# MLP loop of a two-block transformer kernel: stationary tiles at other addresses, two small extra matmuls, and a wait between the third and the fourth ternary tile

## The edit

Three things are changed in the MLP phase. The low part of `hT` moves by 64 bytes, the high part of `uT` by 96 and its low part by 256 (the gaps after them are cut so that `x2T` stays where it was). In the loop, a matmul with 32 stationary columns and 64 moving columns, whose result nobody reads, is put after the first matmul of the third tile in `mlp_down`, and another in front of the second tile of `ffn_down`. Also in the loop, TensorE waits ahead of the fourth tile of `ffn_down` for the end of the last matmul of the third.

```diff
-            hT = [sb(ph, f"hT_{k}", [P, M, N], F32R) for k in "hl"]
+            hT_h = sb(ph, "hT_h", [P, M, N], F32R)
+            gap(ph, "gap_hT", 64)
+            hT = [hT_h, sb(ph, "hT_l", [P, M, N], F32R)]
             z_sb = sb(ph, "z_sb", [P, T, D])
 
             u_sb = sb(ph, "u_sb", [P, M, N])
-            gap(ph, "gap_uT", 64)
-            uT = [sb(ph, f"uT_{k}", [P, M, N], F32R) for k in "hl"]
+            gap(ph, "gap_uT", 96)
+            uT_h = sb(ph, "uT_h", [P, M, N], F32R)
+            gap(ph, "gap_uT_l", 160)
+            uT = [uT_h, sb(ph, "uT_l", [P, M, N], F32R)]
...
-            gap(ph, "gap_x2T", 448)
+            gap(ph, "gap_x2T", 192)
...
-        pool_levels, = sem("pool_levels")
+        pool_levels, third_mm = sem("pool_levels", "third_mm")
...
                     both(0)
+                    if not isinstance(j, int) and t == 2:
+                        nc.tensor.matmul(pT[0:GB, 0, 0:2 * GB], hT[1][:, 0, 0:GB], w2_hl[:, 0, 0:2 * GB], start=True, stop=True)
                     for m in range(M):
...
                 for t in tiles:
                     if t % 2 == 0:
                         pe.wait_ge(r2_done, T * (i + 1) + 3 + t // 2)
+                    if not isinstance(i, int) and t == 1:
+                        nc.tensor.matmul(pT[0:GB, 0, 0:2 * GB], uT[0][:, 0, 0:GB], fq2[:, 0, 0:2 * GB], start=True, stop=True)
+                    if not isinstance(i, int) and t == 3:
+                        pe.wait_ge(third_mm, i)
                     for a in range(2):
                         for m in range(M):
                             mm = product(pO[:, t // 2, t % 2 * D:(t % 2 + 1) * D], t, a, m)
+                    if not isinstance(i, int) and t == 2:
+                        mm.then_inc(third_mm, 1)
```

## What the kernel has to compute

```python
def attn_block(src, ...):                      # x is (16, 512, 256)
    x = src + linear_attention(layer_norm(src, g1, be1), ...)
    h = gelu(layer_norm(x, g2, be2) @ w1 + b1, approximate=False)   # 256 -> 1024
    return x + h @ w2 + b2                                          # 1024 -> 256

def ffn_block(x, W1, b1, W2, b2):
    Wq1, Wq2 = quantize(W1), quantize(W2)      # each entry -1, 0 or 1
    h = relu(einsum('bsd,fd->bsf', x, Wq1) + b1)
    return einsum('bsf,df->bsd', h, Wq2) + b2

x = layernorm(x + attn_block(x, ...))
x = layernorm(x + ffn_block(x, ...))
```

## Baseline

| | before |
|---|---|
| median of 3 runs | 870.05 us (867.91 to 870.79) |
| profiled execution: time / span | 868.91 us / 867.1 us |
| TensorE matmul busy | 849.0 us (98%), 5800 matmuls |
| TensorE weight load busy | 736.7 us (85%), 5800 loads |
| VectorE / ScalarE / GpSimd busy | 730.7 (84%) / 526.7 (61%) / 280.8 us (32%) |
| mean granted TensorE clock | 0.999 |
| chain that ended last: TensorE | 82% of the span |

### Profiler output for the unedited kernel

How to read it: one execution, slowest core, us unless ns; L and a number is a source line. 1 busy time by engine, 2 the same in 40 slices (tenths; PEclk the granted TensorE clock), 3 DMA queues, 4 the chain that set the end, 5 groups by cost and what they waited for, 6 DMA issues and landing times.

```text
span 867.1 us, 16920 instructions
## 1 busy us (share of the span) xinstructions
PE 849.0 (98%) x5800; PEld 736.7 (85%) x5800; DVE 730.7 (84%) x1765; ACT 526.7 (61%) x933; POOL 280.8 (32%) x286
## 2 busy tenths in 40 slices
PE   6999999999999999999999999999999999999997
PEld 4888888888888788988889898898988889888896
DVE  6889999999888997887878879788887878878776
ACT  3777756676665647484574846657475574845724
POOL 1032443434242515224043340424314152240421
PEclk9999999999999999999999999999999999999999
DMA  9134343443511222315232242322324223152201
GB/s 316 62 123 159 110 170 123 147 147 110 185 55 43 74 73 74 122 48 169 73 97 97 73 150 79 110 97 73 128 75 136 91 78 121 48 169 73 73 25 50
DMA packets 45690, 91.56 MB, mean 106 GB/s; under 512 B 4944, under 2 KB 29392, under 8 KB 45648
## 3 DMA queue, kind: packets, MB, share of 16 engines
q1 hardware_dynamic: 45232, 90.20, 30.3%
q10 hardware_dynamic: 416, 0.80, 0.3%
HBM read 52.71 MB, written 38.27 MB: 105 GB/s over the span
## 4 chain that ended last, share of the span: by engine, by line
PE 82%; DVE 9%; DMA 5%; ACT 2%; issue 1%; SPq 1%; POOLq 0%; POOL 0%; ACTq 0%; DVEq 0%
PE pH L1286 29%; PE pO L1475 13%; PE pO L1433 13%; PE pH L1455 13%; PE pO L1438 7%; DMA w_raw<-xhat_blocks 2%; DMA xhat_blocks<-w_raw 2%; PE pO L1286 2%; PE pT L1276 1%; PE pH L1352 1%; PE pT L1352 1%; DVE fq L953 1%; DVE w_raw L254 1%; DMA qkv_raw<-qkv_w_dram 1%; DVE x_sb L792 1%
## 5 line engine op out<-in xcount | busy, mean ns | idle before, releaser
L304 POOL TENSOR_TENSOR rstd<-veps,half 128x4 f32<-128x4 f32 x62 | 75.1, 1212 | 414.1 <-DVE veps L297 412.4
L1433 PE MATMUL pO<-w_hl,hT_h 128*128 128x512 f32 x512 | 131.1, 392 | 0.0
L1059 DVE TENSOR_TENSOR hT_l<-pH,hT_h 128x512 fp32r<-128x512 f32 x128 | 86.8, 688 | 47.8 <-ACT hT_h L681 47.7
L676 ACT ACTIVATE pH<-pH,b1c 128x512 f32<-128x512 f32 x128 | 84.7, 662 | 55.0 <-PE pH L1286 48.1
L1433 PEld LDWEIGHTS pO<-w_hl,hT_h 128*128 128x128 f32 x512 | 92.1, 189 | 16.5
L726 ACT ACTIVATE u_sb<-pH,cols 128x512 f32<-128x512 f32 x128 | 87.0, 689 | 24.5 <-PE pH L1455 24.5
L1190 DVE TENSOR_TENSOR uT_l<-u_sb,uT_h 128x512 fp32r<-128x512 f32 x128 | 88.5, 692 | 5.9 <-ACT uT_h L730 1.7
L693 ACT ACTIVATE x1T_h<-x 128x512 fp32r<-128x512 f32 x28 | 16.1, 624 | 113.4 <-DMA x<-x_blocks 113.4
L1286 PE MATMUL pH<-x1T_h,w_h 128*128 128x512 f32 x256 | 79.4, 391 | 1.9 <-DVE hT_l L1059 1.7
L681 ACT ACTIVATE hT_h<-pH 128x512 fp32r<-128x512 f32 x128 | 77.1, 602 | 4.0
L1286 PE MATMUL pH<-x1T_l,w_h 128*128 128x512 f32 x256 | 79.0, 390 | 0.0
(11 more groups left out here) (167 smaller groups left out, 1831.1 us busy)
## 6 DMA issues: line engine op xcount, KB each, us to landing
x_blocks<-blocks SPq DMA_DIRECT2D x28, 512.0 KB, 2.6
src_sb<-src_dram SPq DMA_DIRECT2D x16, 512.0 KB, 3.3
x_dram<-x_sb SPq DMA_DIRECT2D x16, 512.0 KB, 2.6
x_in<-x_dram SPq DMA_DIRECT2D x16, 512.0 KB, 3.6
r_sb<-src_dram SPq DMA_DIRECT2D x16, 512.0 KB, 3.3
out_dram<-o_sb SPq DMA_DIRECT2D x15, 512.0 KB, 3.3
x<-x_blocks SPq DMA_DIRECT2D x56, 128.0 KB, 2.9
x_turned<-x_blocks SPq DMA_DIRECT2D x56, 128.0 KB, 3.0
```

What stands on the lines that cost most here:

```text
L304: nc.gpsimd.tensor_tensor(rstd[n][:], veps[n][:], half4[:], ALU.pow).then_inc(scale_done[n], 1)
L676: nc.scalar.activation(pH[:, m % 4], pH[:, m % 4], ACT.Gelu, bias=b1c[:, m:m + 1]).then_inc(g_done, 1)
L1059: nc.vector.tensor_tensor(hT[1][:, m], pH[:, m % 4], hT[0][:, m].bitcast(F32), ALU.subtract).then_inc(hl_done, 1)
L1433: return nc.tensor.matmul(pO[:, t % 2], hT[0][:, m, t * P:(t + 1) * P], w2_hl[:, m], start=m == 0, stop=m == M - 1)
```

## A guess before measuring

TensorE's unbroken matmul stream was taken to bound the MLP loop. From 870.05 us, plus 5.0 for the wait, plus 2.0 for the small matmuls, minus 2 for the addresses: 875 us, range 865 to 880 us.

## Timing with the edit

New time over old: 1.0075, so slower.

The changed kernel takes 876.34 us (median, 875.04 to 877.38) against 870.0 us for the kernel before, timed beside it. The ratio is 1.0075, 95% interval 1.0056 to 1.0095, so it is slower by 4.9 to 8.3 us.

The account below looks back on a forecast made before the run.

Parts of the forecast that it names:

- Time added to TensorE's stream is paid in full: In the 13 MLP loop steps, whatever is added to TensorE's unbroken run of matmuls lengthens the kernel by its full time.
- the largest certain cost: Wait ahead of the fourth tile of `ffn_down`: 0.38 us a step, 5.0 us in 13 steps.
- what the empty pipeline costs: Ahead of the fourth `ffn_down` tile both overlaps are lost: start to start 0.50 instead of 0.118 us.
- The small matmuls: Two 64-column matmuls in each of 13 loop steps, about 0.04 to 0.118 us each: 1.0 to 3.1 us.
- The addresses: Loop matmuls with `hT` or `uT` stationary: 1 ns gained on each of 128 gives 1.7 us; 0 to 3 us back expected.
- The other side of the forecast: Addresses and shifted load phase take 6 to 8 ns off 128 loop matmuls; about 865 us; faster by over 0.3%: 0.28.

## Looking back

### Why the prediction was right, and where its terms were off

**Time added to TensorE's stream is paid in full: right.** The 48 and 32 matmuls up kept their 10.91 and 7.25 us in a step of the loop, and the step grew by what `mlp_down` and `ffn_down` grew, 0.045 and 0.469 us. In 13 steps that is 6.7 us, where the timed kernel went from 870.0 to 876.34 us.

**The main cause is the wait ahead of the fourth tile.** Taking the wait (with its signal) out of the changed kernel shortens `ffn_down` from 8.009 to 7.683 us. That is 0.326 us a step and 4.2 us in 13 steps, of a loss of 0.513 us a step and 6.7 us. In timed runs that kernel took 870.71 us beside 868.23 us for the kernel before (+0.32%), where the whole change costs +0.75% (876.34 beside 870.0 us). The prediction called the wait the largest certain cost, and it is. Its worth depends on what stands around it: added alone to the kernel before it cost 0.273 us a step, added to the kernel with both small matmuls at the old addresses 0.395 us (`ffn_down` 7.448 to 7.843).

**That the wait costs what the empty pipeline costs: right, and shown.** With the same wait put on the end of the matmul eight places further back, `ffn_down` took 7.540 us, exactly as before, and the kernel 868.45 beside 869.05 us. So neither the wait nor the signal has a price by itself here; the end of the last matmul, the way of its signal and the unhidden load behind it have.

**The size of that term: 5.0 us forecast, 4.2 us measured.** The forecast took 0.281 us to the end of the matmul, 0.188 us for the load and an estimated 0.03 us for the signal, 0.50 us in all instead of 0.118. In the changed kernel the first matmul behind the wait starts 333 ns after the one ahead of it and the next one 222 ns later, 555 ns where two matmuls otherwise take 236: 0.32 us. The step that was mis-sized is the weight load, put in at its recorded 188 ns. The record of the first matmul behind the wait begins together with its load, and its successor starts 222 ns later instead of 113 to 118, so 104 to 109 ns of the load are visible. (The profile models the ends of matmuls; their starts are recorded. The modelled record says the same: 385 ns long against 276, 109 ns more.) The signal was mis-sized the other way: it is recorded 289 ns after the start of the last matmul and the next one starts 44 ns after it, so 333 - 276 = 57 ns lie between the modelled end and the new start, where 30 were put in. The Trainium skill, "TensorE: Matmul & The Clock Gate", section "LDWEIGHTS (loading the stationary operand)", gives a load's time as its columns divided by 1.2 in ns, 107 ns for 128 columns; this trace agrees (104 to 109 ns visible, and 188 against 108 ns recorded for 128 and 32 columns, 80 ns for 96 columns).

**The small matmuls: 1.0 to 3.1 us forecast with 2.0 in the sum, 2.7 us measured.** With the new addresses in place they add 11.217 - 11.130 = 0.087 us to `mlp_down` and 7.683 - 7.563 = 0.120 us to `ffn_down`, 0.207 us a step. It is not the 64 columns that cost (the matmul behind follows after 30 ns) but the matmul behind it, which starts 199 ns ahead of its own successor instead of 118. That the 30 ns are too short to hide its 128-column load is the likely reason, argued from these distances and not tried by itself. A matmul with 64 columns thus costs about what one with 256 does (0.118 us). The forecast had this size as its upper end but put in less.

**The addresses: 2 us back forecast, 0.2 us measured.** This is the term that failed most. The addresses alone change `mlp_down` by -0.042 and `ffn_down` by +0.023 us, -0.019 us a step, and that kernel took 868.77 beside 869.05 us. The forecast took 3 ns between two kinds of 512-column matmul (0.230 us between starts with `hT`, 0.227 us in the ternary block) for an effect of the operands. The trace of the kernel before shows another reason: the first five distances of 512-column matmuls behind a block of 256-column ones are long, 228 to 236 ns, and those behind them 226 to 227 ns. So it is with `hT`, and so it is with the operands of the GELU block behind `ffn_down` (233, 236, 228, 233 and 230 ns, then 227). Its pairs there start 0.47, 0.46 and 0.46 us apart, then 0.45:

```profile
513.31 0.63 PE L1286 MATMUL pH<-x1T_h,w_h 128*128 128x512 f32 x2
513.78 0.62 PE L1286 MATMUL pH<-x1T_h,w_l 128*128 128x512 f32 x2
514.24 0.62 PE L1286 MATMUL pH<-x1T_l,w_h 128*128 128x512 f32 x2
514.70 0.62 PE L1286 MATMUL pH<-x1T_h,w_h 128*128 128x512 f32 x2
```

The new addresses left that as it was (0.230 us on average with `hT`). The errors of the wait and of the small matmuls cancelled by luck, and that of the addresses remained: 5.0 + 2.0 - 2 = 5.0 us forecast, 4.2 + 2.7 - 0.2 = 6.7 us in the traces, and a time of 876.3 us against 875 us.

**The other side of the forecast: the mechanism exists, but hardly works in the changed kernel.** It said that a shifted phase of the loads could take nanoseconds off every matmul. With the small matmuls alone, at the old addresses, the 48 matmuls behind the one in `ffn_down` came every 113 instead of 118 ns; this gave back about 0.2 us and made `ffn_down` 0.092 us shorter, so that the kernel stayed level (868.74 beside 869.05 us). It is 4.5 ns and not the 6 to 8 ns supposed, for 48 matmuls and not 128. At the new addresses it does not come in `ffn_down`: with the small matmuls and no wait, `ffn_down` took 7.683 us against 7.448 at the old ones. In the changed kernel only the six distances behind the small matmul of `mlp_down` are 113 to 114 ns. That is why two parts which are each neutral alone (-0.019 and +0.020 us a step) cost 0.187 us together; the timed runs show it too, 0.32% (0.21 to 0.44%) over the kernel before, where each alone lay within 0.14%. So of the 0.513 us, 0.326 are the wait, and 0.187 the small matmuls once the addresses have taken their repayment away. Why the addresses decide this stays open: the two parts of `uT` were not moved one by one, `u_sb`, `z_sb`, `r2`, `x2` and `x2b` moved with them, and the new addresses with the wait but without the small matmuls were not run.

### What to carry to other kernels

In this unbroken stream a wait for a matmul 8 places ahead of the last cost nothing, and a wait for the last one cost about 0.33 us at its place each time (0.27 to 0.40 us with the change of rhythm around it), because neither its end nor the next weight load is hidden. A very small matmul between 128-column loads cost 0.11 us at its place, about as much as one with 256 columns. Parts of a change that are neutral alone must still be timed together when they touch addresses and order of the same stream.

### What the runs showed of the hardware that was not expected

The same 256-column matmuls, with the same operands at the same addresses and a full granted clock, run in two steady rhythms, 118 and 113 ns from start to start. A single disturbance moved the stream from one to the other, and it stayed there until the group ended. A small matmul took it from 118 to 113 ns for 48 matmuls. A wait took it from 118 to 113 ns in one kernel (the last half tile took 0.91 instead of 0.94 us), and from 113 back to 118 ns in another. At the new addresses of `uT` neither rhythm is steady: with the addresses alone the distances vary from 113 to 125 ns around a mean of 118, in the same order in every tile.

The new addresses changed the pattern inside `mlp_down` too, where only the low part of `hT` has moved among TensorE's operands: the 32 matmuls with it came every 118 ns, where before one distance in eight was 113 and the others 119 to 120 ns, and `mlp_down` took 0.042 us less in a step. The Trainium skill, "TensorE: Matmul & The Clock Gate", section "Single matmul latency", gives (398 + columns) / 2.4 ns for a single bf16 matmul; estimates by it are 192.5 and 272.5 ns for 64 and 256 columns, and the traces, at a granted clock of 1.00 and with ends that are modelled, have 192 and 276 to 281 ns. Its section "Back-to-back issue gap" has 262 cycles for 256 columns at 2.4 GHz, by which the estimate is 109 ns; the quick rhythm is 4 ns above that, the slow one 9 ns. What holds a stream in one rhythm stays open.
